# Rows of four attention sequences turned by way of DRAM, features reordered for long loads, sign of s0 in the split of the rows

### What does this kernel compute?

```python
def _ffn(x, k0, k1, k2, s0, s1, s2):          # k*: booleans; w = +1 where true, else -1
    h = concatenate([x, -x], axis=-1)         # 256 features
    h = relu(s0 * (h @ w0)) * 2               # 512
    h = relu(s1 * (h @ w1)) * 2               # 512
    return s2 * (h @ w2)                      # 128

def _attn(x):                                 # per sequence: 256 rows of 128
    q, k, v = split(x @ W_qkv + b_qkv, 3, axis=-1)
    A = softmax(where(tril, q @ k.T / sqrt(128), -inf))
    C = w0 * v_prev + w1 * v + w2 * v_next    # 3 taps along the sequence
    return A @ C - diag(A)[:, None] * (w2 * v_next)

x = x + 0.5 * _ffn(_layernorm(x))             # x: [8, 256, 128] float32
x = x + _attn(_layernorm(x))
x = x + 0.5 * _ffn(_layernorm(x))
```

### Which lines change?

Rows of attn(4) to attn(7) are turned by VectorE's block transpose and by way of DRAM, straight into `xt_attn`; ffn1(3) is turned on TensorE instead. For turned FFN jobs the rows are written in another order, so that the pieces stored to DRAM are 256 bytes, the scale is put into the layer norm's variance, and the low half of the split is made by GpSimd. The features of k1 and k2 are assigned to partitions by `(p c)` in place of `(c p)`, and those of the layers' outputs are permuted to match when the weights are made. Jobs turned on TensorE take weights without the sign of s0; the sign is in the scale of the split of their rows. Two of the twelve warm-ups at the start and one later on are taken out. The written order of every engine's work is another one.

```diff
-WARM_UP = 12
+WARM_UP = 10
-TURNED = [(1, 3), (1, 4), (1, 5), (1, 6), (1, 7), (2, 0), (2, 1), (2, 2), (2, 3), (2, 4)]
+TURNED = [(1, 4), (1, 5), (1, 6), (1, 7), (2, 0), (0, 4), (2, 1), (0, 5), (0, 6), (2, 2), (2, 3), (0, 7), (2, 4)]
...
             def keep_blocks(job):
...
-                for q in range(P // 32):
-                    sp.dma_start(turned_blocks[i, :, :, q].rearrange("(b r) t j -> r t b j", r=32),
-                                 turned[c][32 * q:32 * q + 32].rearrange("r t (b j) -> r t b j", j=32)).then_inc(blocks_moved[c], 16)
+                for q in range(Q):
+                    part = slice(R * q, R * q + R)
+                    if job[0] < FFN_SLOTS:
+                        dst = turned_blocks[i, :, q].rearrange("(b r) k -> r b k", r=R)
+                        src = turned[ffn_copy(job)][part].rearrange("r b t j -> r b (t j)")
+                    else:
+                        dst = turned_blocks[i].rearrange("(b r) q k -> r b (q k)", r=R).rearrange("r b (t q j) -> q r t b j", t=T, j=R)[q]
+                        src = xa_turned[attn_copy(job)][part]
+                    sp.dma_start(dst, src).then_inc(blocks_moved[i % TURN_SEMS], 16)
...
-            sp.dma_start(k1_u8[:], k1.rearrange("(c p) f -> p c f", p=P)).then_inc(k1_loaded, 16)
+            sp.dma_start(k1_u8[:], k1.rearrange("(p c) f -> p c f", p=P)).then_inc(k1_loaded, 16)
...
         def _(pool):
+            def variance(job):
+                ...
+                if k < FFN_SLOTS and turn_number(job) is not None:
+                    nc.gpsimd.tensor_scalar(ln_var[:, i], ln_mv[:, i, :, 1], XN_SCALE ** -2, LN_EPS * XN_SCALE ** -2,
+                                            ALU.mult, ALU.add).then_inc(var_done, 1)
...
+                    nc.gpsimd.tensor_tensor(ln_mean_shift[:, i], ln_neg_mean[:, i], ln_rstd[:, i], ALU.mult).then_inc(var_done, 1)
+                    pool.wait_ge(var_done, next(var_count))
+                    nc.gpsimd.tensor_scalar(ln_shift[:, i], ln_mean_shift[:, i], 1.0, 1.0, ALU.mult, ALU.add).then_inc(shift_done[k], 1)
+
+            def split_lo_turned(job):
+                s, n, c = job[0], job[1], ffn_copy(job)
+                pool.wait_ge(xt_hi_ready[s], n + 1)
+                nc.gpsimd.tensor_tensor(xt_lo[c][:].rearrange("p (t q r) -> p t q r", t=T, r=R), by_blocks(xt_rows[c][:]),
+                                        xt_hi[c][:].rearrange("p (t q r) -> p t q r", t=T, r=R), ALU.subtract).then_inc(turned_lo_ready[s], 1)
...
-            make_w1_block(3)
-            make_w1_block(2)
+            make_w1_block(2)
+            make_w1_block(1)
+            make_w1_block(3)
...
         def _(act):
-                nc.scalar.activation(xt_hi[c][:], src, ACT.Copy, scale=XN_SCALE).then_inc(xt_hi_ready[s], 1)
+                    nc.scalar.activation(xt_hi[c][:], ps_ffn[s][:, 0, 0:S], ACT.Copy, scale=x_scale[:]).then_inc(xt_hi_ready[s], 1)
...
+                    nc.scalar.copy(xt_hi[c][:].rearrange("p (t q r) -> p t q r", t=T, r=R), by_blocks(xt_rows[c][:])).then_inc(xt_hi_ready[s], 1)
...
             split_hi_xt(ffn1(0))
-            sign_w0()
+            make_w1_block(0)
             split_hi_xt(ffn1(1))
             h1_hi_half(ffn1(0), 0)
-            make_w1_block(1)
             h1_hi_half(ffn1(0), 1)
-            make_w1_block(0)
...
         def _(dve):
+                nc.vector.tensor_scalar(x_scale[:], s_half[:, 0:1], XN_SCALE, None, ALU.mult).then_inc(x_scale_ready, 1)
...
         def _(pe):
             def layer1_half(job, half):
-                pe.wait_ge(xt_lo_ready[s], n + 1)
+                if turn_number(job) is None:
+                    pe.wait_ge(xt_lo_ready[s], n - turns_before(job) + 1)
+                    weights = w0_diff
+                else:
+                    pe.wait_ge(turned_lo_ready[s], turns_before(job) + 1)
+                    pe.wait_ge(w0_ready, 1)
+                    weights = w0
...
             transpose_rows(ffn1(0))
             warm_up(3)
             transpose_rows(ffn1(1))
-            pe.wait_ge(w0_ready, 1)
+            pe.wait_ge(w0_step, 1)
             layer1_half(ffn1(0), 0)
+            layer1_half(ffn1(0), 1)
+            layer1_half(ffn1(1), 0)
             transpose_projections()
-            layer1_half(ffn1(0), 1)
-            warm_up(1)
-            layer1_half(ffn1(1), 0)
             layer1_half(ffn1(1), 1)
-            transpose_rows(ffn1(2))
             for j in range(FB):
                 pe.wait_ge(w1_ready[j], 1)
             layer2_half(ffn1(0), 0)
+            transpose_rows(ffn1(2))
...
-            transpose_attn_rows(attn(4))
...
-            transpose_attn_rows(attn(5))
...
-            transpose_attn_rows(attn(6))
...
-            transpose_attn_rows(attn(7))
```

More of the change, by code:

```diff
@@ L114, in macaron_kernel @@
         xa = copies("xa", [P, T, D], F32, ATTN_COPIES)
+        prob_turned = copies("prob_turned", [P, 3, Q, R], F32, ATTN_COPIES)
+        xa_turned = copies("xa_turned", [P, T, Q, R], F32, ATTN_COPIES)
         xt_attn = copies("xt_attn", [P, S], F32, ATTN_COPIES)
@@ L159, in macaron_kernel @@
         turn_done = sem("turn_done")
-        blocks_moved = {c: sem(f"blocks_moved{c}") for s in range(2) for c in range(s, FFN_COPIES, FFN_SLOTS)}
+        turned_probs = nc.dram_tensor("turned_probs", [B, P, 3, Q, R], F32, kind="Internal").ap()
+        blocks_moved = [sem(f"blocks_moved{i}") for i in range(min(TURN_SEMS, len(TURNED)))]
         SLOTS = FFN_SLOTS + ATTN_SLOTS
@@ L219, in turn_number, with prob_turn, prob_transposes, wait_turned @@
         def turn_number(job):
-            layer = 1 if job[3] < B else 2
+            layer = 0 if job[0] >= FFN_SLOTS else 1 if job[3] < B else 2
             return TURNED.index((layer, job[2])) if (layer, job[2]) in TURNED else None
         def turns_before(job):
-            slot, n = job[0], job[1]
-            before = [i for i in range(n) if FFN_JOBS[slot][i] in TURNED]
-            return len(before), sum((n - i) % (FFN_COPIES // FFN_SLOTS) == 0 for i in before)
+            if job[0] >= FFN_SLOTS:
+                return sum((0, b) in TURNED for b in range(job[2] % ATTN_SLOTS, job[2], ATTN_SLOTS))
+            return sum(j in TURNED for j in FFN_JOBS[job[0]][:job[1]])
+        def prob_turn(b):
+            return TURNED.index((3, b)) if (3, b) in TURNED else None
+        def prob_transposes(job):
+            return sum(prob_turn(b) is None for b in range(job[2] % ATTN_SLOTS, job[2], ATTN_SLOTS))
+        def wait_turned(engine, i, parts):
+            engine.wait_ge(blocks_moved[i % TURN_SEMS], 16 * (5 * (i // TURN_SEMS) + parts))
+        def by_blocks(rows):
+            return rows.rearrange("p q t r -> p t q r")
+        def normalised(job, dst, t):
+            if job[0] >= FFN_SLOTS or turn_number(job) is None:
+                return dst[:, t], x_sb[:, job[2], t]
+            return (dst[:].rearrange("p t (b j) -> p (t b j)", j=R).rearrange("p (b t j) -> p t b j", t=T, j=R)[:, t],
+                    x_sb[:, job[2], t].rearrange("p (b j) -> p b j", j=R))
+        def rows_ready(job):
+            k = job[0]
+            return turned_xn_ready[k] if k < FFN_SLOTS and turn_number(job) is not None else xn_ready[k]
         def x_part(b):
@@ new lines, in keep_probs @@
+            def keep_probs(job):
+                i = prob_turn(job[2])
+                sp.wait_ge(turn_done, i + 1)
+                if i >= TURN_SEMS:
+                    sp.wait_ge(blocks_moved[i % TURN_SEMS], 80 * (i // TURN_SEMS))
+                for q in range(Q):
+                    sp.dma_start(turned_probs[job[2], :, :, q].rearrange("(b r) m j -> r m b j", r=R),
+                                 prob_turned[attn_copy(job)][R * q:R * q + R]).then_inc(blocks_moved[i % TURN_SEMS], 16)
@@ L288, in _ @@
             keep_blocks(ffn1(5))
+            load_turned(ffn1(5))
+            keep_values(attn(0))
+            load_neighbours(attn(0))
             keep_blocks(ffn1(6))
-            keep_values(attn(0))
-            load_turned(ffn1(5))
-            load_neighbours(attn(0))
+            keep_values(attn(1))
             load_turned(ffn1(6))
-            keep_values(attn(1))
+            load_neighbours(attn(1))
             keep_blocks(ffn1(7))
-            load_neighbours(attn(1))
             load_turned(ffn1(7))
@@ L414, in _ @@
             conv_values(attn(0))
+            add_diagonal(attn(0))
+            split_lo_turned(ffn1(6))
             rstd_shift(attn(3))
-            add_diagonal(attn(0))
             conv_values(attn(1))
@@ L420, in _ @@
             rstd_shift(attn(4))
+            split_lo_turned(ffn1(7))
+            rstd_shift(ffn2(1))
             conv_values(attn(2))
-            rstd_shift(ffn2(1))
+            rstd_shift(attn(5))
             add_diagonal(attn(2))
-            rstd_shift(attn(5))
+            split_lo_turned(ffn2(0))
             conv_values(attn(3))
+            rstd_shift(attn(6))
             add_diagonal(attn(3))
             rstd_shift(ffn2(2))
```

(178 more changed lines are left out.)

495 lines of the change are left out of this document (249 added, 246 removed).

### What did one profiled run look like?

One profiled execution on the slowest core, in us unless ns is written; L12 is line 12 of the kernel. 1 busy time (PEld: TensorE's weight loads), 2 busy tenths in 40 slices (PEclk: granted clock), 3 DMA queues, 4 the chain that ended last, 5 costly groups with the idle time before them and its releaser, 6 DMA issues.

```text
span 119.9 us, 3078 instructions
## 1 busy us (share of the span) xinstructions
PE 115.3 (96%) x1101; PEld 101.5 (85%) x1101; DVE 97.2 (81%) x317; ACT 79.1 (66%) x194; POOL 71.9 (60%) x157
## 2 busy tenths in 40 slices
PE   6989999999999999999999999999999999999990
PEld 2358899999889988989998989998989998988990
DVE  1989998986998979987997899879986974577651
ACT  4079696869595984879767696759675818554110
POOL 4673464444489999999978989944976954000000
PEclk9999999999999999999999999999999999999999
DMA  2990222234435013133234434033270000000044
GB/s 87 208 277 1 33 66 41 66 48 112 125 76 137 22 44 87 50 72 102 42 93 136 104 49 101 11 93 98 33 218 9 0 3 0 5 0 0 0 140 128
DMA packets 24936, 8.74 MB, mean 73 GB/s; under 512 B 12488, under 2 KB 24920, under 8 KB 24920
## 3 DMA queue, kind: packets, MB, share of 16 engines
q1 hardware_dynamic: 24104, 8.47, 27.9%
q10 hardware_dynamic: 816, 0.07, 0.5%
HBM read 5.12 MB, written 3.42 MB: 71 GB/s over the span
## 4 chain that ended last, share of the span: by engine, by line
PE 91%; DMA 4%; SPq 2%; DVE 0%; issue 0%
PE ps_ffn L1026 19%; PE ps_ffn L1027 19%; PE ps_ffn L1037 5%; PE ps_ffn L1038 5%; PE ps_attn L1098 5%; PE ps_ffn L1014 5%; PE ps_ffn L1013 5%; PE ps_attn L1027 4%; PE ps_attn L1026 4%; DMA wqkv<-in_w_qkv 4%; PE ps_attn L1065 3%; PE ps_attn L1074 3%; PE ps_attn L1082 3%; PE ps_attn L1089 2%; PE ps_attn L1081 1%; PE ps_attn L998 1%
## 5 line engine op out<-in xcount | busy, mean ns | idle before, releaser
L1026 PE MATMUL ps_ffn<-h_hi,w 128*128 128x256 f16 x208 | 46.8, 273 | 0.0
L1027 PE MATMUL ps_ffn<-h_lo,w 128*128 128x256 f16 x208 | 46.8, 273 | 0.0
L466 ACT ACTIVATE h_hi<-ps_ffn 128x512 f16<-128x512 f32 x26 | 15.4, 597 | 11.8 <-PE ps_ffn L1027 11.7
L1027 PEld LDWEIGHTS ps_ffn<-h_lo,w 128*128 128x128 f16 x208 | 20.4, 98 | 3.0
L1026 PEld LDWEIGHTS ps_ffn<-h_hi,w 128*128 128x128 f16 x208 | 20.4, 98 | 2.5 <-ACT w L516 0.2
L734 DVE SCALAR_TENSOR_TENSOR h_lo<-ps_ffn,h_hi 128x512 f16<-128x512 f32 x26 | 17.4, 679 | 2.0 <-ACT h_hi L466 1.9
L727 DVE SCALAR_TENSOR_TENSOR h_lo<-ps_ffn,h_hi 128x512 f16<-128x512 f32 x26 | 17.3, 676 | 1.5 <-ACT h_hi L460 1.4
L460 ACT ACTIVATE h_hi<-ps_ffn 128x512 f16<-128x512 f32 x26 | 15.3, 597 | 2.7 <-PE ps_ffn L1014 2.5
L349 POOL TENSOR_TENSOR ln_rstd<-ln_var,neg_half 128x2 f32<-128x2 f32 x20 | 14.1, 703 | 1.7
L345 POOL TENSOR_TENSOR ln_var<-ln_mv,eps 128x2 f32<-128x2 f32 x20 | 4.2, 211 | 17.3 <-DVE ln_mv L702 17.3
L699 DVE BATCH_NORM_STATS2 ln_stats<-x_sb 128x6 f32<-128x128 f32 x48 | 11.4, 279 | 2.1 <-DMA x_sb<-in_x 1.9
(11 more groups left out here) (110 smaller groups left out, 263.2 us busy)
## 6 DMA issues: line engine op xcount, KB each, us to landing
turned_blocks<-turned SPq DMA_DIRECT2D x40, 32.0 KB, 2.0
xt_rows<-turned_blocks SPq DMA_DIRECT2D x10, 128.0 KB, 2.2
neighbours<-v_rows SPq DMA_DIRECT2D x8, 128.0 KB, 2.2
v_above<-neighbours SPq DMA_DIRECT2D x8, 128.0 KB, 2.2
v_below<-neighbours SPq DMA_DIRECT2D x8, 128.0 KB, 2.5
out_y<-x_sb SPq DMA_DIRECT2D x8, 128.0 KB, 2.3
x_sb<-in_x SPq DMA_DIRECT2D x1, 512.0 KB, 5.7
x_sb<-in_x SPq DMA_DIRECT2D x2, 128.0 KB, 2.2
```

What stands on the lines that cost most here:

```text
L466: nc.scalar.activation(h2_hi[c][:, HALF * half:HALF * half + HALF], ps_ffn[s][:, half], ACT.Relu).then_inc(h2_hi_ready[s], 1)
L1026: nc.tensor.matmul(dst, w, h1_hi[c][:, j], start=(j == 0), stop=False)
L1027: last = nc.tensor.matmul(dst, w, h1_lo[c][:, j], start=False, stop=(j == FB - 1))
```

### How long did it take before?

| | |
|---|---|
| median of 3 runs | 121.57 us (121.22 to 122.63) |
| the profiled execution | 121.73 us, span 119.9 us |
| TensorE busy | 115.3 us (96%), 1101 matmuls |
| VectorE busy | 97.2 us (81%) |
| ScalarE busy | 79.1 us (66%) |
| GpSimd busy | 71.9 us (60%) |
| DMA | 8.74 MB in 24936 packets, 12488 of them under 512 B |
| chain that ended last | TensorE 91%, DMA 4% |

### What was predicted before the run?

TensorE was taken to bound the kernel (91% of the chain of waits); 0.88 us from its stream plus 0.4 us at the head, best sum 1.3 us, against 0.1 us for small gaps, gave 120.4 us from 121.57, range 119.2 to 122.2.

### Did it help?

Change in run time: +1.8%.

The changed kernel takes 124.45 us (median of 4 runs, 123.76 to 125.92) against 122.1 us for the kernel before in the same comparison (121.22 to 123.19): ratio 1.0183, 95% interval 1.0141 to 1.0224. It is slower by 1.8%. The forecast was 120.4 us with a range up to 122.2.

The account below looks back on a forecast made before the run.

Parts of the forecast that it names:

- TensorE bounds the kernel, and its stream gets 0.88 us shorter: TensorE's stream: attention transposes 0.88 us out, one warm-up 0.22 us out, ffn1(3) transposes 0.22 us in; net 0.88 us less.
- The head gains 0.4 us: Start of the kernel: two fewer warm-ups and unsigned weights, only the split of x waited for; 0.4 us earlier.
- The blocks of w1, said to gate layer 2: Start of layer 2: w1 blocks, three now on GpSimd, gate it, so nothing more was counted there.
- The round trips need lead, but the traffic is small; 0.1 us for small gaps: Rows turned by way of DRAM: small traffic; late low halves or diagonals could open TensorE gaps; 0.1 us taken.
- The other side: GpSimd's full stretch: 8 us behind, late low halves, TensorE waits 3 us, 123.3 us; 0.15 chance given for slower.

### Why was the prediction wrong?

The main cause: the round trips by DRAM that replaced 0.88 us of transposes brought TensorE 2.1 us of waiting for two loads, at the value projections of attn(4) (1.08 us) and attn(6) (0.99 us), where it had waited for nothing. Cutting eight of nine low halves on GpSimd to two columns left those waits (2.2 us) and the time (ratio to the kernel before 1.0214, 1.0183 in the changed kernel). Putting the transposes back on TensorE removed the waits. With whole low halves that took 1.0121, 0.6% less with intervals that overlap; with cut ones 1.0104 against 1.0214, 1.1% less with intervals apart. So the round trips account for a third to a half of the loss.

Point by point:

- *TensorE bounds the kernel, and its stream gets 0.88 us shorter.* Right for the stream: it has 1092 matmuls for 1101, eight transposes and three warm-ups out, two transposes in. That it bounds the kernel held before; after, its share of the chain is 58% for 91%.
- *The head gains 0.4 us, since two warm-ups go and the signed weights are no longer waited for.* Wrong. Layer 1 started at 7.32 us, 7.27 before. I took the wait that ended last before (ScalarE's signed weights) away and did not look at what ended next to it: the signed weights were done at 7.22 us and the low half of x at 7.06, so at most 0.16 us were to be had. VectorE's first normalised rows came 0.3 us later (5.10 for 4.78 us), behind an operation that waited for the load of the weights' signs, and the sign had gone into the split, so that ScalarE now waits for the scalars' arithmetic on VectorE too (x_scale, done at 6.11 us, 0.03 us after the transposes). The split ran at 6.18 us, where it had run at 6.22. Layer 2 gained 0.18 us only, though 0.44 us of transposes and warm-up had been taken from ahead of it. The blocks of w1, said to gate layer 2, were not the last to come: GpSimd had made its three by 9.02 us, and layer 2 waited for VectorE's low half until 10.28.
- *The round trips need lead, but the traffic is small; 0.1 us for small gaps.* This is the step that failed most: the term of 0.1 us measured 2.7 us, the growth of TensorE's gaps after 48 us, and 2.1 us of it were waits for those two loads. The traffic was small, with the DMA engines 30% busy in the mean and 52% from 72 to 84 us. What counts is SyncE's written order. A load waits in the queue behind other jobs' stores and behind their waits: attn(4)'s rows were turned at 50.2 us and were back at 60.8. With 2.0 us and 2.3 us for a store and a load the transfers alone are under half of it. The stores of attention rows, in 128-byte pieces, took 0.61 us each to issue; those of FFN rows, now in 256-byte pieces, 0.43 us. SyncE spent 9.4 of the 12 us from 48 to 60 us issuing, where it had spent 7.5, and 9.3 of those from 72 to 84 us, where it had spent 4.3.
- *The other side: GpSimd falls behind, 3 us, 123.3 us.* Near in size by luck (the kernel lost 2.3 us against the kernel before in the same comparison, TensorE's gaps after 48 us grew by 2.7), wrong in cause. GpSimd took on 7.2 us in all (79.1 for 71.9), and a low half took 0.67 us. With 3.8 us of it taken off the changed kernel nothing improved (1.0214 for 1.0183). A share of 90% busy over a long stretch does not say that its users wait.

The Trainium skill, page "DMA: Bandwidth & Descriptors", section "Anatomy of one DMA — SWDGE (gpsimd) path", says that DMA engines do not wait on semaphores: a wait is made on the issuing sequencer before dispatch. The trace agrees. With attn(4)'s load moved ahead, the load of attn(5) was issued at 64.01 us, after SyncE had waited 1.0 us for its stores to land, and ffn2(1)'s came out right behind, at 64.40. Its section "Rules for kernel authors" advises to issue a DMA early and wait on its semaphore late. Here both halves of the round trip were issued late, the stores 1.6 us after the rows were turned and the load 1.8 us after the stores had landed.

Moving loads forward in SyncE's order did not by itself bring the time back, and this is the second finding. With attn(4)'s load issued ahead its wait vanished, and 1.0 us returned six microseconds later, over two queues that each work in written order: a load in SyncE's held ScalarE's split, which held ScalarE's copy for the scores. With one, two and three loads moved the ratios were 1.0138, 1.0152 and 1.0177, none apart from 1.0183. TensorE's gaps after 48 us stayed at 2.6 and 2.2 us with two and three (0.3 before, 3.0 in the changed kernel). In the profiles each wait taken away uncovered the next, at ScalarE, at VectorE, at GpSimd, and after the cut at attn(7)'s load. Only with three small VectorE operations moved later as well was there a gain: 1.0105, with an interval that still overlaps, and with the low halves cut 1.0068 against 1.0214 for the cut alone, intervals apart. How that gain is shared between the three loads and the VectorE operations no run separates, and even this best variant stayed above the kernel before.

What stays open: how the rest is shared between the new written order of the five engines, the head and GpSimd. With attention back on TensorE 1.2% is left, 1.0% with the low halves cut too. The old order with only the new parts was not tried. Part of that rest is likely my placement of ScalarE's copies: 0.9 of the 1.8 us of gaps in that kernel are waits for ScalarE soon after it stood idle for 2.47 and 2.01 us at such a copy, but no run placed them elsewhere.

### What carries over to other kernels?

In a kernel whose TensorE never waits, work that leaves TensorE by way of a transfer has to be priced by the queue it goes through: list what the issuing engine has to do between the data's readiness and the load, add the waits of those entries, and compare with the time at which the consumer asks. When a wait is removed, read the next engine in the same stretch before counting the gain, since in-order queues pass the delay on. And a wait named as the last before an event is only worth the distance to the one just ahead of it, here 0.16 us where 0.4 was counted.

### What did the runs show of the hardware?

The time that SyncE needed to issue a store went with its pieces and not only with its bytes. All are 32 KB (min/median/max ns; the first two lines are of the changed kernel, in 256 and 128 bytes a piece, the third is of the kernel before, 128 bytes):

```profile
L315 SPq DMA_DIRECT2D turned_blocks<-turned x36: 303/432/1022, 15.6 to 84.6; - x36
L315 SPq DMA_DIRECT2D turned_blocks<-xa_turned x16: 570/609/1640, 51.8 to 80.1; - x16
```

```profile
L261 SPq DMA_DIRECT2D turned_blocks<-turned x40: 575/611/869, 11.9 to 84.2; - x40
```

In one profiled execution, that of three loads earlier, TensorE waited 1.3 us for its first rows until 6.83 us. A little later its granted clock fell to 0.50, the 1.2 GHz level, and was back at 2.4 GHz by 13 us. The columns are the stretch, TensorE's busy time, the granted clock, DMA share and GB/s:

```profile
7.00:9.00 2.00, 1.66 (x10) 0.92 1.07 305
9.00:11.00 2.00, 2.00 (x12) 0.50 0.01 3
11.00:13.00 2.00, 2.00 (x15) 0.72 0.00 0
13.00:15.00 2.00, 2.00 (x21) 1.00 0.00 0
```

In the changed kernel's profile, where TensorE waited 0.8 us at that place, the clock stayed at 1.00. The mean granted clock of the execution shown was 0.986. Of the 50 executions of the changed kernel and its variants two more had 0.986; the lowest of 33 recorded for the kernel before, with its longer warm-up, was 0.996. That is too few to say that the thinner warm-up is the cause, and those two have no profile.
